# One root chain for both layer norms, and attention sums inverted and spread in two halves

### Which function is being tuned?

```python
for i in range(L):
    xn = layer_norm(x, ln1_w[i], ln1_b[i])
    x = x + mha(xn, mask, in_proj_w[i], in_proj_b[i], out_proj_w[i], out_proj_b[i])
    xn = layer_norm(x, ln2_w[i], ln2_b[i])
    h = jax.nn.gelu(xn @ ffn1_w[i].T + ffn1_b[i], approximate=False)
    x = x + (h @ ffn2_w[i].T + ffn2_b[i])
```

### Which lines change?

One set of buffers of 8 columns holds both norms (columns 0 to 3 the second norm of group n-1, 4 to 7 the first norm of group n+2), with one semaphore for all steps. The first norm's statistics move from the body's end to before the maximum (3, 1). One chain `root` takes both norms in mid body; the scaling of the first norm stays near the end, before the maximum of (n+1, 1, 2). The reciprocal is done on two halves of the sums: chunks 0 and 1 in mid body, chunks 2 and 3 where the whole was done before. SyncE joins and spreads each half by itself: the first later in the same body, the second at the start of the next. GpSimd's split of the first norm is written at the end of body n instead of the start of body n+1, which in its unrolled list is the same place.

```diff
+        def root(lo, hi):
+            dve.wait_ge(ln_steps, steps[0])
+            for t in range(lo, hi):
+                dve.bn_aggr(norm_mean_var[:, t, :], norm_stats[:, t, :]).then_inc(ln_steps, 1)
...
+            for i in range(NEWTON):
+                y, new = norm_root[i % 2][:, lo:hi], norm_root[(i + 1) % 2][:, lo:hi]
...
-        def sums_inverted(n):
+        def sums_inverted(n, i):
             for s in apart:
-                dve.wait_ge(s.sem, s.after(n))
-            dve.reciprocal(inverse_split, inverse_split).then_inc(divided.sem, 1)
+                dve.wait_ge(s.sem, s.after(n, 2 * i + 2))
+            part = inverse_split[P // 4 * i:P // 4 * (i + 1), :]
+            dve.reciprocal(part, part).then_inc(divided.sem, 1)
...
         def body(kind, n, g, swap, l, ahead, front, back, tail):      # VectorE
             if front:
                 maxima(n, 2, 2)
                 maxima(n, 3, 0)
+            if first:
+                norm1_stats(group(g, 2))
+            if front:
                 maxima(n, 3, 1)
...
                 maxima(n, 3, 2)
+            if back or first:
+                root(0 if back else TT, 2 * TT if first else TT)
             if back:
-                norm2_root(n, group(g, -1))
                 norm2_scaled(n, group(g, -1))
...
+            if front:
+                sums_inverted(n, 0)
             if ahead:
                 maxima(n + 1, 0, 2)
...
+            if first:
+                norm1_scaled(n + 2, group(g, 2))
             if ahead:
-                    norm1(n + 2, group(g, 2))
                 maxima(n + 1, 1, 2)
             if front:
-                sums_inverted(n)
+                sums_inverted(n, 1)
...
         def body(kind, n, g, swap, l, ahead, front, back, tail):      # SyncE
             if back:
-                join_sums(n - 1)
+                join_sums(n - 1, 1)
             if front:
                 maximum(n, 1)
             if back:
-                spread_sums(n - 1)
+                spread_sums(n - 1, 1)
...
                 heads_high(n + 1, 1)
+            if front:
+                join_sums(n, 0)
+            if ahead:
                 heads_low(n + 1, 1)
             if front:
+                spread_sums(n, 0)
                 take_apart(n, 2)
```

More of the change, by code:

```diff
@@ L387, in decoder @@
             .rearrange("p (k t n) -> p k t n", k=KD, t=TT) for h in range(2)] for buf in shared["xT32"]]
-    norm_buf = [NormBuffers(sb, f"norm{i + 1}", shared["dve_gate"]) for i in range(2)]
+    norm_stats = sb("norm_stats", [P, 2 * TT, 6], F32)
+    norm_mean_var = sb("norm_mean_var", [P, 2 * TT, 2], F32)
+    norm_var, norm_square, norm_slope = (sb(f"norm_{name}", [P, 2 * TT], F32) for name in ("var", "square", "slope"))
+    norm_half = sb("norm_half", [P, 2 * TT], mybir.dt.int32)
+    norm_root = [sb(f"norm_root{i}", [P, 2 * TT], F32) for i in range(2)]
     QK = shared["QK"]
@@ L409, in decoder @@
     nb1_ps, nb2_ps, qb_ready, fb_ready = sig("nb1_ps", 1), sig("nb2_ps", 1), sig("qb_ready", 1), sig("fb_ready", 1)
-    ln1_steps, z1 = sig("ln1_steps", NORM_STEPS), sig("z1", TT)
+    ln_steps, z1 = sem("d_ln_steps"), sig("z1", TT)
     zh, zl, zT_in = ([sig(f"{name}{i + 1}", per, unit) for i in range(2)]
@@ L423, in decoder @@
     apart = [sig(f"apart{i}", 2 * C // 2, 16) for i in range(2)]
-    divided, spread = sig("divided", 2), sig("spread", 2, 16)
+    divided, spread = sig("divided", 3), [sig(f"spread{i}", 2, 16) for i in range(2)]
     oh, ol = sig("oh", 1), sig("ol", 1)
@@ L428, in decoder @@
     xb1, xb2 = sig("xb1", 1), sig("xb2", 1)
-    ln2_steps, z2 = sig("ln2_steps", NORM_STEPS), sig("z2", TT)
+    z2 = sig("z2", TT)
     H_ps, h_f, h_h = sig("H_ps", KF), sig("h_f", KF), sig("h_h", KF)
@@ L533, in _ @@
     def _(sp):
-        for s in (*raw_in, *row_in, *heads_in, *m_in, *apart, spread, *zT_in, start.x0_in, start.ctx_in):
+        for s in (*raw_in, *row_in, *heads_in, *m_in, *apart, *spread, *zT_in, start.x0_in, start.ctx_in):
             sp.sem_inc(s.sem, s.credit())
@@ L576, in take_apart @@
                 sp.wait_ge(oh.sem, oh.after(n - 1))
+            if c == 2:
+                sp.wait_ge(spread[1].sem, spread[1].after(n - 1))
             sp.dma_start(inverse_split[4 * C * c:4 * C * (c + 1), :], OTs[1:P:P // C, c % 2, :])\
@@ L579, in take_apart, with join_sums, spread_sums @@
             sp.dma_start(rows_at[P // C * c:P // C * (c + 1), :, :], OTs[0:P:2, c % 2, :]).then_inc(apart[c % 2].sem, 16)
[L581 to L589, removed]
+        def join_sums(n, i):
+            sp.wait_ge(divided.sem, divided.after(n, i + 1))
+            sp.dma_start(inverse_rows[H // 2 * i:H // 2 * (i + 1), :], inverse_split[P // 4 * i:P // 4 * (i + 1), :])\
+              .then_inc(spread[i].sem, 16)
+        def spread_sums(n, i):
+            sp.wait_ge(spread[i].sem, spread[i].after(n, 1))
+            sp.dma_start(sums_at[P // 2 * i:P // 2 * (i + 1), :, :],
+                         inverse_rows[H // 2 * i:H // 2 * (i + 1), :].unsqueeze(1).to_broadcast([H // 2, HD, GT]))\
+              .then_inc(spread[i].sem, 16)
         def raw(l, chunks):
@@ L1117, in _ @@
     def _(dve):
-        for s in (w_lo, qb_ready, fb_ready, rows_ready, ln1_steps, z1, zl[1], mx_in, divided, ol, xo, ln2_steps, z2,
+        for s in (w_lo, qb_ready, fb_ready, rows_ready, z1, zl[1], mx_in, divided, ol, xo, z2,
                   y_x, h_l[1],
@@ L1157, in hidden_bias, with stats @@
                .then_inc(fb_ready.sem, 1)
-        def norm1(n, g):
+        steps = [0]
+        def stats(g, first, tiles):
+            part_from_wait(dve, shared["dve_gate"])
+            for t in tiles:
+                dve.bn_stats(norm_stats[:, first + t, :], x[:, bass.ds(g * TT + t, 1), :]).then_inc(ln_steps, 1)
+            steps[0] += len(tiles)
+        def root(lo, hi):
+            dve.wait_ge(ln_steps, steps[0])
+            part_from_wait(dve, shared["dve_gate"])
+            for t in range(lo, hi):
+                dve.bn_aggr(norm_mean_var[:, t, :], norm_stats[:, t, :]).then_inc(ln_steps, 1)
+            k = steps[0] + hi - lo
+            var, half, square, slope = (b[:, lo:hi] for b in (norm_var, norm_half, norm_square, norm_slope))
+            dve.wait_ge(ln_steps, k)
+            dve.tensor_scalar(var, norm_mean_var[:, lo:hi, 1], EPS, None, ALU.add).then_inc(ln_steps, 1)
+            dve.wait_ge(ln_steps, k + 1)
+            dve.tensor_scalar(half, var.bitcast(mybir.dt.int32), 1, None, ALU.logical_shift_right).then_inc(ln_steps, 1)
+            dve.wait_ge(ln_steps, k + 2)
+            dve.tensor_scalar(norm_root[0][:, lo:hi].bitcast(mybir.dt.int32), half, -1.0, float(0x5F3759DF),
+                              ALU.mult, ALU.add).then_inc(ln_steps, 1)
+            k += 3
+            for i in range(NEWTON):
+                y, new = norm_root[i % 2][:, lo:hi], norm_root[(i + 1) % 2][:, lo:hi]
+                dve.wait_ge(ln_steps, k)
+                dve.tensor_tensor(square, y, y, ALU.mult).then_inc(ln_steps, 1)
+                dve.wait_ge(ln_steps, k + 1)
+                dve.scalar_tensor_tensor(slope, square, -0.5, var, ALU.mult, ALU.mult).then_inc(ln_steps, 1)
+                dve.wait_ge(ln_steps, k + 2)
+                dve.scalar_tensor_tensor(new, slope, 1.5, y, ALU.add, ALU.mult).then_inc(ln_steps, 1)
+                k += 3
+            steps[0] = k
@@ L1161, in norm1, with scaled, norm1_stats, norm1_scaled @@
+        def scaled(i, g, first, done):
+            dve.wait_ge(ln_steps, steps[0])
+            for t in range(TT):
+                at = first + t
+                dve.tensor_scalar(z[i][:, t:t + 1, :], x[:, bass.ds(g * TT + t, 1), :], norm_mean_var[:, at, 0:1],
+                                  norm_root[NEWTON % 2][:, at:at + 1], ALU.subtract, ALU.mult).then_inc(done.sem, 1)
+        def norm1_stats(g):
+            stats(g, TT, range(TT))
+        def norm1_scaled(n, g):
             dve.wait_ge(zl[0].sem, zl[0].after(n - 1))
-            layer_norm(dve, lambda t: x[:, bass.ds(g * TT + t, 1), :], lambda t: z[0][:, t:t + 1, :], norm_buf[0],
-                       ln1_steps.sem, lambda k: ln1_steps.after(n, k), z1.sem)
+            scaled(0, g, TT, z1)
@@ L1169, in normed_low, with outputs @@
                .then_inc(zl[1].sem, 1)
-        def sums_inverted(n):
+        def sums_inverted(n, i):
             for s in apart:
+                dve.wait_ge(s.sem, s.after(n, 2 * i + 2))
+            part = inverse_split[P // 4 * i:P // 4 * (i + 1), :]
+            dve.reciprocal(part, part).then_inc(divided.sem, 1)
+        def outputs(n):
+            for s in spread:
                 dve.wait_ge(s.sem, s.after(n))
-            dve.reciprocal(inverse_split, inverse_split).then_inc(divided.sem, 1)
-        def outputs(n):
-            dve.wait_ge(spread.sem, spread.after(n))
             dve.tensor_tensor(rows_at, rows_at, sums_at, ALU.mult).then_inc(divided.sem, 1)
@@ L1207, in norm2_stats @@
             dve.wait_ge(xo.sem, xo.after(n - 1, k + 1))
```

(31 more changed lines are left out.)

### Where does the old version spend its time?

How to read it: one execution, slowest core, us unless ns; L and a number is a source line. 1 busy time by engine, 2 the same in 40 slices (tenths; PEclk the granted TensorE clock), 3 DMA queues, 4 the chain that set the end, 5 groups by cost and what they waited for, 6 DMA issues and landing times. The chain is left out here.

```text
span 3557.7 us, 73973 instructions
## 1 busy us (share of the span) xinstructions
PE 3153.5 (89%) x28528; PEld 2054.0 (58%) x28528; DVE 2779.0 (78%) x4938; ACT 2160.8 (61%) x3288; POOL 1736.4 (49%) x1676
## 2 busy tenths in 40 slices
PE   4788898888898888888885889699999999999998
PEld 2455555555555555555553556466666666666665
DVE  4777778777777778877755798898888888888867
ACT  3566666565666666665662767566666666666665
POOL 3354544444444545444443553574444444444475
PEclk8899999999999999999997899799999999999999
DMA  4323333333433333432322222100000000000001
GB/s 121 84 71 60 81 80 80 67 69 66 90 78 68 72 63 90 85 67 67 68 55 65 63 78 67 65 25 26 1 26 23 4 26 1 26 1 26 1 13 36
DMA packets 263086, 191.98 MB, mean 54 GB/s; under 512 B 158448, under 2 KB 234480, under 8 KB 260592
## 3 DMA queue, kind: packets, MB, share of 16 engines
q1 hardware_dynamic: 262736, 187.24, 22.0%
HBM read 49.35 MB, written 8.39 MB: 16 GB/s over the span
## 5 line engine op out<-in xcount | busy, mean ns | idle before, releaser
L2861 POOL TENSOR_TENSOR e_hT<-e_h,e_hT 128x512 f16<-128x512 f32 x512 | 614.5, 1202 | 600.0 <-ACT e_hT L2610 576.9
L1227 DVE TENSOR_REDUCE mx<-maxima_pair 128x4 f16<-128x1024 f32 (+1 forms) x384 | 468.9, 1221 | 194.4 <-PE maxima_pair L747 194.3
L2604 ACT ACTIVATE e_h<-e_h,e_b 128x512 f32<-128x512 f32 x512 | 365.4, 714 | 415.5 <-DVE e_h L2690 415.5
L93 PE MATMUL bank<-xT,w_half 128*128 128x512 f16 x2400 | 571.7, 386 | 51.0 <-ACT hT L994 26.0
L1348 POOL TENSOR_SCALAR_AFFINE_SELECT PR<-PR 128x512 f32<-128x512 f32 (+1 forms) x384 | 308.3, 803 | 621.1 <-ACT PR L1010 621.0
L1010 ACT ACTIVATE PR<-scores_pair 128x1024 f32<-128x1024 f32 x384 | 391.6, 1020 | 314.8 <-PE scores_pair L759 314.5
L93 PE MATMUL bank<-w_half,hT 128*128 128x256 f16 x3072 | 391.0, 289 | 56.8 <-DVE hT L1139 56.8
L93 PEld LDWEIGHTS bank<-xT,w_half 128*128 128x128 f16 x2400 | 219.9, 99 | 336.5 <-issue 54.7
L2548 PE MATMUL bank<-VS,e_hT 128*128 128x256 f16 x3072 | 389.0, 273 | 5.9 <-DVE VS L2653 4.6
L2548 PE MATMUL bank<-e_w,e_hT 128*128 128x256 f16 x3072 | 388.7, 273 | 4.5 <-POOL e_hT L2861 4.3
L93 PEld LDWEIGHTS bank<-w_half,hT 128*128 128x128 f16 x3072 | 308.9, 104 | 125.5 <-issue 70.6
(11 more groups left out here) (218 smaller groups left out, 6186.5 us busy)
## 6 DMA issues: line engine op xcount, KB each, us to landing
QS<-QK SPq DMA_DIRECT2D x240, 128.0 KB, 2.1
KS<-QK SPq DMA_DIRECT2D x192, 128.0 KB, 2.1
On<-OTs SPq DMA_DIRECT2D x128, 128.0 KB
OTs<-inverse SPq DMA_DIRECT2D x32, 512.0 KB, 7.5
PR<-in_expert_weights SPq DMA_DIRECT2D x16, 1024.0 KB, 5.0
stage<-in_weights SPq DMA_DIRECT2D x48, 256.0 KB, 3.3
xT<-in_x SPq DMA_DIRECT2D x8, 512.0 KB, 4.2
xT_f<-xT SPq DMA_DIRECT2D x8, 512.0 KB, 3.8
```

The source lines that it names most:

```text
L93: last = pe.matmul(out, stat(a, k), mov(b, k), start=(k == 0 and n == 0), stop=(k == tiles - 1 and n == 2))
L1227: dve.tensor_reduce(out, src, AX.X, ALU.max, negate=True).then_inc(mx_in.sem, 1)
L2604: act.activation(h32[r % 2][:, j, :], h32[r % 2][:, j, :], ACT.Gelu, bias=b1[:, e, m:m + 1], scale=1.0 / WS)\
L2861: pool.tensor_tensor(hT[r % 2][1][:, f, part], h32[r % 2][:, j, :], hT[r % 2][0][:, f, part], ALU.subtract)\
```

### What were the times without the change?

| | us |
|---|---|
| median of three runs (3562.47 to 3564.29) | 3563.95 |
| profiled execution | 3559.41 |
| its span | 3557.7 |
| TensorE busy, matmuls (share of span) | 3153.5 (89%) |
| VectorE busy | 2779.0 (78%) |
| ScalarE busy | 2160.8 (61%) |
| GpSimd busy | 1736.4 (49%) |
| between two reciprocals of neighbouring steady bodies (1192.82 and 1248.80 us) | 55.98 |

### What was predicted before the run?

TensorE sets the decoder's pace, waiting mostly for VectorE. Gains of 1.4 and 0.7 us a body, less 0.5 and 0.3 us mid-body, net 1.3 us, 39 us over 30 bodies: 3525 us, between 3496 and 3560.

### What happened to the run time?

The kernel now needs 3.1% more time.

The change made the kernel slower: 3672.16 us (median of four runs, 3659.9 to 3679.12) against 3563.21 us, a ratio of 1.0308 with a 95% interval of 1.0272 to 1.0345. The profiled execution took 3677.64 us.

The account below looks back on a forecast made before the run.

Parts of the forecast that it names:

- TensorE is bound by waits for VectorE, and the first norm's chain is what makes its hidden-layer subtractions late: Decoder body: TensorE waits most for VectorE; the late second matrix, behind the first norm's chain, costs 1.72 us a body.
- the sum: Per decoder body: gains of 1.4 and 0.7 us less mid-body costs of 0.5 and 0.3 us, net 1.3 us.
- the three waits that it names: TensorE in 352 us: 19.3 us for maxima, 8.6 for the hidden layer's low halves, 3.9 for the transposed norm.
- Eight columns cost hardly more than four, and VectorE gets back some 6 us a body: Norm chain, 7.4 us at the body's end: time is per operation, so joining both norms frees some 6 us.
- The second spread moves half the rows, so VectorE's wait of 1.52 us for it goes, and with it 0.7 us of TensorE's: Second spread: VectorE's 1.52 us wait goes, and about 0.7 us that TensorE spends on the next maximum.
- TensorE gets 1.4 of the 1.72 us of the hidden-layer wait: Hidden layer: of VectorE's freed time TensorE should get 1.4 us a body, from a wait of 1.72 us.
- TensorE's mid-body wait for a maximum grows from 1.59 us by about 0.5 us: Mid body: four more aggregations and the gap's overflow lengthen TensorE's 1.59 us wait by about 0.5 us.
- The strongest way to the other side: SyncE's queue: new transfers delay the second reciprocal; end gain gone, 0.8 us mid-body costs left, about 3588 us; slower: 0.10.
- the rivals: Ways to a slower kernel; the one spelled out, new transfers ahead in SyncE's queue, gave about 3588 us; slower: 0.10.

### Why was the prediction wrong?

The prediction was 3525 us, faster, and the kernel took 3672.2 us. **The main cause of the loss is that a spread of half the sums (the transfer that copies each head's inverted sums to the partitions that use them) has 8 rows outermost instead of 16, and such a transfer ran at about half the rate.** The first spread of a body ran at mostly 46 to 55 GB/s with 8 rows and at 64 to 150 GB/s with 16. With the halves issued from 16 rows (each half joined twice, nothing else altered) the kernel took 3522.1 us instead of 3672.2; with the same 16 rows issued as two transfers of 8 rows it took 3670.2 us, and as two transfers of 16 rows 3527.7 us.

Point by point:

- *TensorE is bound by waits for VectorE, and the first norm's chain is what makes its hidden-layer subtractions late.* Borne out by the change's one root chain for both norms alone, with the sums whole: the kernel took 3537.7 us against 3564.0 us (ratio 0.9929), and TensorE's wait for those subtractions, 14.6 us in 700 us of the trace before, was gone. One count was wrong, though the sum doesn't use it: the three waits that it names add to 31.8 us in 352 us of the trace before, 5 us a body and not 8; all of TensorE's waits listed in that stretch come to 47 us, 7.5 us a body.
- *Eight columns cost hardly more than four, and VectorE gets back some 6 us a body.* The first part is right: the shortest squares take 166 ns with 8 columns and 161 ns with 4. (The means, 468 and 650 ns, mix these with squares of up to 0.66 and 1.09 us.) VectorE's busy time fell by 145.9 us over the span, 4.6 us for each of 32 bodies.
- *The second spread moves half the rows, so VectorE's wait of 1.52 us for it goes, and with it 0.7 us of TensorE's.* This is the step that failed. I sized the transfer by its bytes. In the changed kernel 256 KB took 8.46 us from issue to use, 512 KB before 7.59 us; the wait was 3.43 us, TensorE's wait behind it 2.66 us instead of 0.76 us. The shape stood in the change's code: 16 heads outermost became 8. With 16 rows the step came true: VectorE waited 2.2 us in all for the spread sums from 700 to 1400 us, where it had waited 37.9 us with 8 rows and 16.4 us before the change.
- *TensorE gets 1.4 of the 1.72 us of the hidden-layer wait.* It got none in the change as made: 2.20 us in one body, and 22.6 us in ten times from 700 to 1400 us against 14.6 us in nine before. The second reciprocal stands ahead of those subtractions in VectorE's list and waits for the moves of sums (the transfers that take the attention's sums apart), which are queued behind the first spread. With that spread issued behind these moves, the hidden-layer wait was gone from the list; with the spread at its place but from 16 rows, it was still 11.2 us in ten times. So this term failed by the place in the queue, and the slow rate made it worse.
- *What a longer wait of TensorE costs.* The sum had only the wait in it. But behind a wait of 2.66 us the granted clock was 0.67 for 4.2 us, and twelve matmuls took 4.11 us instead of 2.75 us. Over the span TensorE's busy time for the same matmuls rose by 54.8 us, nearly half of the 118.2 us by which the span grew, and its mean granted clock fell from 0.966 to 0.952. An estimate from these means, with levels of 1.2 and 2.4 GHz: some 242 us of the span before and 353 us after were at the lower one, and half of the difference is 55 us, as much as the rise.
- *TensorE's mid-body wait for a maximum grows from 1.59 us by about 0.5 us.* Mis-sized on the base: the body I read was not typical. Its neighbours before the change waited mostly 2.8 to 3.0 us there, and after it mostly 2.7 to 3.2 us, so this step added little on either side.
- *The strongest way to the other side: transfers ahead of the third and fourth moves hold up the second reciprocal, 3588 us.* The hold-up was there, 4.05 us at one issue and 7.3 us of VectorE's waiting, and it kept the hidden-layer wait alive. It was not the price: with the first spread issued behind these moves the hold-up at the issue was gone and the time still 3657.3 us. The rate of the transfers was not among the rivals, so the loss was more than four times theirs.

That the kernel with spreads from 16 rows took 3522.1 us, close to the predicted 3525, bears out the terms only in part: there the hidden-layer wait had fallen from 14.6 us in nine times to 11.2 us in ten, not by 1.4 of 1.72 us each, so the nearness of the two numbers is luck in part.

The Trainium skill, page DMA: Bandwidth & Descriptors, section Why a DMA increments its semaphore by 16 and not by 1, states that such a transfer is split over the largest number of DMA engines, up to 16, that divides the slowest dimension of both sides. By that rule 8 rows use 8 engines. The traces agree as far as they go: in the windows of a body's first spread a mean share of 0.43 to 0.48 of 16 engines with 8 rows, 0.75 to 0.77 with 16. Which engines ran isn't to be seen in them.

The two parts of the change don't add up. The one root chain alone gained 26.2 us, the sums in halves alone lost 94.3 us, and together they lost 108.9 us. So the chain's gain was not only lost beside the slow spreads; why the sum is worse by some 41 us was not tested.

### What carries over to other kernels?

Cutting a transfer in two halves the bytes, not always the time: look at the outermost dimension of both sides before and after the cut, and keep it at 16 if it was 16 (only 8 and 16 were tried here), if need be by doubling rows. When a split transfer feeds a pacing engine, read the DMA share and the rate in a window around it first, and choose one that holds no other transfer: the first spread's share of 0.48 at 46 to 55 GB/s showed the fault, while the window of the second, with a transposing DMA beside it, read 0.90. And price a wait of TensorE with the matmuls that follow it, which may run at the lower clock.

### What did the runs show of the hardware that wasn't expected?

- A spread of 256 KB between partitions, issued from the same queue to the same 64 partitions, ran with the DMA engines at a mean share of 0.48 with 8 rows outermost and of 0.75 with 16. Cut in two transfers of 128 KB it was 0.43 with 8 rows each and 0.77 with 16.
- While the slow spread was under way, the issue of a 128 KB move behind it held SyncE's queue for 4.05 us instead of 0.59 us; behind a spread of 16 rows it was held 1.84 us.
- In the changed kernel, waits of TensorE of 2.66 and 3.20 us were followed by stretches at a granted clock of 0.67 and 0.65 (after the second, 24 matmuls took 4.46 us instead of 2.79 us); in the kernel before, a wait of 0.76 us was not. The length of the wait alone doesn't decide it. In the changed kernel another wait of 2.65 us was followed by twelve matmuls in 2.75 us at 1.00. In the kernel before, the granted clock from 711.5 to 715 us, after a mid-body wait of 2.97 us, was 0.68, while from 769 to 773 us, after a wait of the same length, it was 1.00. With two transfers of 8 rows for each half, a wait of 3.60 us was followed by 24 matmuls in 2.78 us.
